# Graph attention with its score vector in a PSUM bank and a new order of work, and recurrent steps that take two gates and the high half first

**Profile.** One profiled execution on the slowest core, in us unless ns is written; L12 is line 12 of the kernel. 1 busy time (PEld: TensorE's weight loads), 2 busy tenths in 40 slices (PEclk: granted clock), 3 DMA queues, 4 the chain that ended last, 5 costly groups with the idle time before them and its releaser, 6 DMA issues.

```text
span 870.1 us, 12215 instructions
## 1 busy us (share of the span) xinstructions
PE 762.4 (88%) x3726; PEld 586.6 (67%) x3726; DVE 665.8 (77%) x1663; ACT 583.3 (67%) x1209; POOL 243.2 (28%) x737
## 2 busy tenths in 40 slices
PE   6999998989999999997588788889986956999986
PEld 4788887767779998876355555556664325777774
DVE  5888865888777887677989999966776565787773
ACT  4555554987776666655398888985664746777873
POOL 5645510000000000011554554325673013323320
PEclk9999999999999999999589999999999887999999
DMA  8400000000000000000000000001000000010101
GB/s 238 126 1 1 2 1 1 0 1 1 0 1 1 1 1 1 1 1 0 0 1 1 2 0 2 1 1 49 1 2 0 0 1 0 26 38 25 37 25 49
DMA packets 21466, 13.90 MB, mean 16 GB/s; under 512 B 749, under 2 KB 19866, under 8 KB 21402
## 3 DMA queue, kind: packets, MB, share of 16 engines
q1 hardware_dynamic: 21402, 13.13, 5.3%
HBM read 8.94 MB, written 4.19 MB: 15 GB/s over the span
## 4 chain that ended last, share of the span: by engine, by line
PE 50%; DVE 24%; ACT 16%; issue 6%; POOL 4%; DMA 0%; DVEq 0%; ACTq 0%; POOLq 0%
PE bank L296 12%; PE bank L298 11%; PE bank L297 11%; ACT scratch_f L897 6%; PE bank L687 6%; PE bank L774 4%; DVE scratch_r_words L1388 3%; DVE scratch_f L1259 3%; DVE scratch_f L1333 3%; PE bank L516 3%; ACT scratch_f L289 2%; PE bank L693 2%; DVE x_stream L1324 2%; ACT scratch_f L906 2%; DVE ln_stats L252 2%
## 5 line engine op out<-in xcount | busy, mean ns | idle before, releaser
L897 ACT ACTIVATE scratch_f<-bank,lstm_bias 128x512 f32<-128x512 f32 (+1 forms) x252 | 146.6, 639 | 23.3 <-DVE scratch_f L1259 15.7
L289 ACT ACTIVATE scratch_f<-x_stream,ln_bias,ln_rstd 128x128 f32<-128x128 f32 x256 | 104.8, 482 | 46.4 <-POOL ln_bias L281 46.4
L486 POOL TENSOR_TENSOR scratch_f<-col_hi,col_lo 128x512 f32<-128x512 f32 x16 | 34.9, 2179 | 315.8 <-DVE col_lo L1275 255.6
L687 PE MATMUL bank<-scratch_f 128*128 128x512 f32 (+3 forms) x256 | 95.0, 514 | 3.6 <-DVE scratch_f L1308 3.6
L296 PE MATMUL bank<-col_hi,scratch_r 128*128 128x512 f32 (+1 forms) x252 | 93.5, 371 | 4.7 <-ACT scratch_f L897 3.1
L296 PE MATMUL bank<-scratch_r 128*128 128x512 f32 (+4 forms) x224 | 85.0, 380 | 10.7 <-DVE state_lo L1275 7.3
L297 PE MATMUL bank<-col_lo,scratch_r 128*128 128x512 f32 (+1 forms) x252 | 92.9, 369 | 0.0
L298 PE MATMUL bank<-col_hi,scratch_r 128*128 128x512 f32 (+1 forms) x252 | 92.7, 368 | 0.0
L296 PE MATMUL bank<-adjT_hi,scratch_r 128*128 128x512 f32 x192 | 79.7, 415 | 8.9 <-DVE scratch_r L1409 6.0
L516 PE MATMUL bank<-ident,scratch_f 128*128 128x128 f32 x304 | 52.6, 302 | 38.3 <-ACT scratch_f L289 16.2
L946 ACT ACTIVATE scratch_f<-scratch_f,soft_bias 128x512 f32<-128x512 f32 (+3 forms) x128 | 80.7, 634 | 0.0
(11 more groups left out here) (187 smaller groups left out, 1879.2 us busy)
## 6 DMA issues: line engine op xcount, KB each, us to landing
x_stream<-in_x SPq DMA_DIRECT2D x16, 256.0 KB, 4.9
out_x<-x_stream SPq DMA_DIRECT2D x16, 256.0 KB, 2.3
adj_rows<-in_adj SPq DMA_DIRECT2D x2, 1024.0 KB, 5.7
scratch_f<-in_L_gnn_Whh SPq DMA_DIRECT2D x1, 768.0 KB, 9.6
scratch_f<-in_L_gnn_W SPq DMA_DIRECT2D x2, 128.0 KB, 2.3
scratch_f<-in_L_gnn_Wqkv SPq DMA_DIRECT2D x1, 192.0 KB, 2.7
scratch_f<-in_L_gnn_Wg SPq DMA_DIRECT2D x2, 64.0 KB, 5.2
gat_w<-in_L_gnn_W SPq DMA_DIRECT2D x1, 64.0 KB, 2.0
```

The costliest lines, as they stand in the source:

```text
L289: i = act.activation(N[:, st.ring(lag, ring), c, :], X[:, bass.ds(b, 1), c, :].rearrange("p o d -> p (o d)"), ACT.Relu, bias=nbias[:, r, c ...
L687: mm = pe.matmul(bank[7][:, t0:T], N[:, r, c, :], PT[:, c, t0:T], start=(c == 0), stop=(c == CH - 1))
L897: i = act.activation(tile_view(TG[:, k, g, :], p), tile_view(bank[4 * k + g], p), ACT.Tanh, bias=lstm_bias[:, p - 1, g:g + 1], scale=1.0 i ...
```

**Old kernel.**

| | before |
|---|---|
| time, median of 3 (lowest to highest) | 874.0 us (869.94 to 875.58) |
| profiled execution, its own time | 871.8 us |
| its span | 870.1 us |
| TensorE (PE) busy | 762.4 us, 88% |
| VectorE (DVE) busy | 665.8 us, 77% |
| ScalarE (ACT) busy | 583.3 us, 67% |
| GpSimd (POOL) busy | 243.2 us, 28% |
| granted TensorE clock, mean | 0.967 |

**Computes.**

```python
def lstm_last(Wih, Whh, bih, bhh, xs):           # gate order i, f, g, o; zero state
    def step(carry, x_t):
        h, c = carry
        g = x_t @ Wih.T + h @ Whh.T + bias
        i, f, gg, o = jnp.split(g, 4, axis=-1)
        c = sigmoid(f) * c + sigmoid(i) * tanh(gg)
        h = sigmoid(o) * tanh(c)
        return ((h, c), None)
# layer 1: two graph convolutions, then for p in 1..4 windows of p nodes go through
# lstm p and its last state replaces the last node of each window

def layer2(h, adj_matrix, W, a):                  # graph attention
    Wh = einsum('bnf,fo->bno', h, W)
    s1, s2 = Wh @ a[:Fout, 0], Wh @ a[Fout:, 0]
    e = s1[:, :, None] + s2[:, None, :]
    e = where(e >= 0, e, 0.2 * e)
    e = where(adj_matrix[None] == 0, -inf, e)
    return einsum('bij,bjo->bio', softmax(e), Wh)
# layer 3: graph convolution with two batch norms; layer 4: causal attention with adj as bias
```

**Patch.** In the graph attention stage the row vector of the score s1 is copied once to PSUM bank 6, and the reduction reads it there. The reduction moves from the end of VectorE's step to between its third and fourth row of scores; the copy of the transposed columns (NT) moves behind the fourth. TensorE attends and transposes the first two blocks of probabilities before it transposes the normed rows. ScalarE copies the first block of probabilities before its third and fourth leaky relu instead of between them. The transposed probabilities alternate between banks 4 and 5.

In the recurrent stage each state product waits for the high half alone, and for the low half only ahead of the first gate's third matmul. VectorE starts the product of two gates when these two are there, instead of three. The number of matmuls, activations and reductions is the same, but for the one copy to PSUM.

```diff
--- before.py
+++ after.py
@@ -302,7 +302,7 @@
 
         def pt_bank(s, c):
 
-            return bank[4 + c % 3 if s is gat else 5 + c % 2]
+            return bank[(4 if s is gat else 5) + c % 2]
 
         def z_kept(h, b):
 
@@ -323,6 +323,7 @@
         ahat_tmp = sem("ahat_tmp")
 
         gate_mm = sem("gate_mm")
+        pair_gates = sem("pair_gates")
         cell_gates = sem("cell_gates")
         all_gates = sem("all_gates")
         cell_parts = sem("cell_parts")
@@ -338,7 +339,7 @@
 
 
 
-        gat = attention_events("gat", "col t1 x_new t2 nt proj s1 u ne_top bias lrelu exp pt_mm pt_dve "
+        gat = attention_events("gat", "v1 col t1 x_new t2 nt proj s1 u ne_top bias lrelu exp pt_mm pt_dve "
                                "pt_act ag_mm ag out_mm rden final")
         att = attention_events("att", "col t1 x_new t2 nt_hi nt w_hi w_split proj qt_hi qt sc u bias exp pt_mm "
                                "pt_dve pt_act ag_mm ag out_mm rden final")
@@ -650,13 +651,16 @@
                             if s == 0:
                                 mm.then_inc(gate_mm, 1)
                         if s > 0:
-                            pe.wait_ge(h_split, q - 1)
-                            hs = (tile_view(STh[:, k, :], p), tile_view(STl[:, k, :], p))
+                            pe.wait_ge(h_hi, q - 1)
+                            hh, hl = tile_view(STh[:, k, :], p), tile_view(STl[:, k, :], p)
                             for g in gates:
                                 o = tile_view(bank[4 * k + g], p)
                                 gs = slice(g * P, (g + 1) * P)
-                                product(pe, o, (WHh[:, p - 2, gs], WHl[:, p - 2, gs]), hs, False,
-                                        True).then_inc(gate_mm, 1)
+                                pe.matmul(o, WHh[:, p - 2, gs], hh, start=False, stop=False)
+                                pe.matmul(o, WHl[:, p - 2, gs], hh, start=False, stop=False)
+                                if g == gates[0]:
+                                    pe.wait_ge(h_split, q - 1)
+                                pe.matmul(o, WHh[:, p - 2, gs], hl, start=False, stop=True).then_inc(gate_mm, 1)
             lstm_loop(pe, lstm_pair)
 
 
@@ -697,12 +701,7 @@
 
                 b = st.b(3)
                 pe.wait_ge(s["exp"], 4 * b + c + 1)
-                if s is gat:
-                    if c == 3:
-                        pe.wait_ge(s["pt_act"], 2 * b + 1)
-                    elif st.from_(3, 1):
-                        pe.wait_ge(s["pt_act"] if c == 2 else s["pt_dve"], 2 * b)
-                elif c >= 2:
+                if c >= 2:
                     pe.wait_ge(s["pt_act"] if c % 2 == 0 else s["pt_dve"], 2 * b + 1)
                 elif st.from_(3, 1):
                     pe.wait_ge(s["pt_act"] if c % 2 == 0 else s["pt_dve"], 2 * b)
@@ -714,13 +713,13 @@
             def gat_step(st):
                 if st.has(0):
                     back_to_rows(st, gat)
+                if st.has(4):
+                    attend(st, gat)
+                if st.has(3):
+                    probs_t(st, gat, 0)
+                    probs_t(st, gat, 1)
                 if st.has(1):
                     rows_to_col(st, gat, 1)
-                if st.has(4):
-                    attend(st, gat)
-                if st.has(3):
-                    probs_t(st, gat, 0)
-                    probs_t(st, gat, 1)
                 if st.has(4):
                     project_out(st, gat, gat_w[:, :])
                 if st.has(3):
@@ -896,6 +895,8 @@
                     act.wait_ge(gate_mm, base + n + 1)
                     i = act.activation(tile_view(TG[:, k, g, :], p), tile_view(bank[4 * k + g], p), ACT.Tanh,
                                        bias=lstm_bias[:, p - 1, g:g + 1], scale=1.0 if g == 2 else 0.5)
+                    if s > 0 and n == 1:
+                        i.then_inc(pair_gates, 1)
                     if n == len(order) - 2:
                         i.then_inc(cell_gates, 1)
                 i.then_inc(all_gates, 1)
@@ -975,11 +976,10 @@
                     lrelu_row(1)
                 if st.has(4):
                     attended(st, 4, gat)
+                if st.has(3):
+                    pt_copy(st, 3, 0, gat)
                 if st.has(2):
                     lrelu_row(2)
-                if st.has(3):
-                    pt_copy(st, 3, 0, gat)
-                if st.has(2):
                     lrelu_row(3)
                 if st.has(3):
                     pt_copy(st, 3, 2, gat)
@@ -1238,13 +1238,15 @@
                 q = SUB[p] + (r * p + s) * 2 + k
                 ti, tg, tf = (tile_view(TG[:, k, g, :], p) for g in (0, 2, 1))
                 cc = tile_view(CC[:, k, :], p)
-                dve.wait_ge(cell_gates, q + 1)
                 if s == 0:
+                    dve.wait_ge(cell_gates, q + 1)
                     dve.scalar_tensor_tensor(out=cc, in0=ti, scalar=1.0, in1=tg, op0=ALU.add,
                                              op1=ALU.mult).then_inc(cell_new, 1)
                     return
                 ta, tb = tile_view(TA, p), tile_view(TB, p)
+                dve.wait_ge(pair_gates, PARTS[p] + (r * (p - 1) + s - 1) * 2 + k + 1)
                 dve.scalar_tensor_tensor(out=ta, in0=ti, scalar=1.0, in1=tg, op0=ALU.add, op1=ALU.mult)
+                dve.wait_ge(cell_gates, q + 1)
                 dve.scalar_tensor_tensor(out=tb, in0=tf, scalar=1.0, in1=cc, op0=ALU.add,
                                          op1=ALU.mult).then_inc(cell_parts, 1)
 
@@ -1350,6 +1352,22 @@
                     ln_stats(dve, st, 0, 1)
                 if st.has(2):
                     u_row(1)
+                    u_row(2)
+                if st.has(1):
+                    b, r = st.b(1), st.ring(1, 2)
+                    dve.wait_ge(ln_normed, NB + b + 1)
+                    if st.from_(1, 1):
+                        dve.wait_ge(gat["s1"], b)
+                    else:
+                        dve.wait_ge(gat["v1"], 1)
+                    if st.from_(1, 2):
+                        dve.wait_ge(gat["lrelu"], 4 * b - 4)
+                    for c in range(CH):
+                        i = dve.tensor_tensor_reduce(NV[:, c, :], N[:, st.ring(1, 4), c, :], bank[6][:, 0:P], 1.0, 0.0,
+                                                     ALU.mult, ALU.add, s1[:, r, c:c + 1])
+                    i.then_inc(gat["s1"], 1)
+                if st.has(2):
+                    u_row(3)
                 if st.has(1):
                     b = st.b(1)
                     dve.wait_ge(gat["t2"], b + 1)
@@ -1357,8 +1375,6 @@
                         dve.wait_ge(gat["proj"], b)
                     dve.tensor_copy(NT, bank[1][:, :]).then_inc(gat["nt"], 1)
                 if st.has(2):
-                    u_row(2)
-                    u_row(3)
                     b, r = st.b(2), st.ring(2, 2)
                     dve.wait_ge(gat["s1"], b + 1)
                     dve.wait_ge(gat["u"], 4 * b + 4)
@@ -1377,17 +1393,6 @@
                     add_out(st, gat)
                 if st.has(3):
                     pt_copy(st, 3, gat)
-                if st.has(1):
-                    b, r = st.b(1), st.ring(1, 2)
-                    dve.wait_ge(ln_normed, NB + b + 1)
-                    if st.from_(1, 2):
-                        dve.wait_ge(gat["lrelu"], 4 * b - 4)
-                    if st.from_(1, 1):
-                        dve.wait_ge(gat["s1"], b)
-                    for c in range(CH):
-                        i = dve.tensor_tensor_reduce(NV[:, c, :], N[:, st.ring(1, 4), c, :], gat_v1_row[:, :], 1.0, 0.0, ALU.mult,
-                                                     ALU.add, s1[:, r, c:c + 1])
-                    i.then_inc(gat["s1"], 1)
             dve.wait_ge(h_split, SUB[SKIP + 1])
             for c in range(CH):
                 i = dve.tensor_tensor(loops[:, c, :], A[:, c, c * P:(c + 1) * P], ident[:, :], ALU.add)
@@ -1423,6 +1428,8 @@
                 if j == 0:
 
                     prepare(A_HAT)
+                    dve.wait_ge(ahat_tmp, 3)
+                    dve.tensor_copy(bank[6][:, 0:P], gat_v1_row[:, :]).then_inc(gat["v1"], 1)
                 if j == 1:
                     for g in A_HAT:
                         c = GROUPS[g][1]
```

More of the change, by code:

```diff
@@ L716, in gat_step @@
                     back_to_rows(st, gat)
-                if st.has(1):
-                    rows_to_col(st, gat, 1)
                 if st.has(4):
@@ L723, in gat_step @@
                     probs_t(st, gat, 1)
+                if st.has(1):
+                    rows_to_col(st, gat, 1)
                 if st.has(4):
@@ L977, in gat_step @@
                     attended(st, 4, gat)
-                if st.has(2):
-                    lrelu_row(2)
                 if st.has(3):
@@ L982, in gat_step @@
                 if st.has(2):
+                    lrelu_row(2)
                     lrelu_row(3)
```

**Effect.** The kernel now needs 2.7% less time.

The changed kernel takes 848.58 us (median of 4, 847.78 to 850.36) against 871.97 us for the kernel before in the same comparison: ratio 0.9733, 95% interval 0.9712 to 0.9754. The prediction said 855 us with a range of 845 to 864; it started from 874.0 us for the kernel before, so the saving it forecast was 19 us, and 23.4 us was measured.

A forecast was written before the change was run, and what follows sets the result against it. The prediction took VectorE to set the pace in graph attention and TensorE to nearly bound the recurrent stage. From 874 us it took 14 for attention and 5 for the recurrent stage: 855 us, range 845 to 864.

The forecast's parts named there:

- The stall: Graph attention: GpSimd's add holds up VectorE operations with two SBUF operands; one of four score reductions takes 2.20 us, its neighbour 0.28.
- The bank: Graph attention: with the score vector in PSUM the reduction's stall goes, and about 1.9 us of VectorE work a step.
- The strongest way to slower: Graph attention: PSUM operand does not free the reduction, two banks add 0.4 us to each of 16 steps; 880 us without recurrent gain.
- The step: Graph attention: a step falls from 10.13 us to an estimated 8.9 us, 1.2 less.
- The new TensorE order: Graph attention: transposes of normed rows leave the step's start; they and the first probabilities fill the wait for the attended copy.
- Twelve steps: Graph attention: about 12 steps show the stall, at 1.2 us less each, 14 us in all.
- The price of two probability banks: Graph attention: two probability banks make the third block wait for ScalarE's copy; no size given outside the slower case.
- The recurrent part: Recurrent stage: 5 us back, from 7.3 us of TensorE waits for the state's low half plus small waits on ScalarE.

**Why the prediction was right about the stall, wrong about what removed it, and short in its sizes.**

**What made the kernel faster.** Before, VectorE's score reduction in graph attention met GpSimd's add of the column halves once in each steady step and took about 2.2 us where 0.28 us is its length. Moving the reduction to another place in VectorE's step is enough to part them: with nothing else changed the kernel took 856.54 us instead of 871.74. The 64 reductions were busy for 34.0 us and are busy for 14.7 us in the changed kernel; the 19.4 us between are ten stalls of 1.9 us. With that VectorE stopped setting the pace (29.46 of 30 us busy before, 28.39 now), and the step fell from 10.13 to 8.40 us. The attention stretch, from the first VectorE operation behind the recurrent stage to the third layer's first statistics, got 18.8 us shorter; the move alone took 17.2 us off it. In its steady part the granted clock was 1.00 in both kernels. The recurrent stage gave the rest.

**The stall, said to be one of two SBUF operands beside the add: right.** With the reduction laid on purpose beside the add, the kernel took 868.65 us with the score vector in SBUF and 852.63 us with it in PSUM, and the stalled reduction took 1.88 us against 0.28. The Trainium skill says so on its page "SBUF — State Buffer", section "Who interferes with whom": a VectorE instruction with two SBUF inputs contends with a GpSimd instruction that reads SBUF, and whichever was issued second waits for the other. The traces agree, with these 1.88 and 0.28 us.

**The bank, said to remove it: right about what it can do, wrong about what did it.** The prediction named the bank first and the move second. With the changed kernel's reduction reading SBUF again the time was 848.40 us, the same as 848.58, and with the kernel before changed in nothing but the place of the reduction it was 856.54 us, 15.2 us less. The PSUM operand alone, in the old place, also removed the stall, but gave only 11.6 us (860.17). In the changed kernel the move has done the work already: the add ends 0.83 us before the first reduction. The strongest way to slower in the prediction, that a PSUM operand would not help and the time would be 880 us, overlooked just this: the move alone would have saved the gain.

**The step, said to be 8.9 us: 8.40.** This is the term that was mis-sized most. The prediction put the step half a microsecond above ScalarE's work, the fullest engine's, and there is hardly any wait left: in the steady stretch ScalarE was busy for 29.84 of 30 us and TensorE for 29.16. (Its 8.4 us for ScalarE is a third of 30 us, a little less than one step of 10.13; counted over whole steps ScalarE worked 8.50 us in a step before and works 8.36 now.) Which of the two engines holds the step at 8.40 us is not shown. ScalarE has only some 0.04 us to spare in a step, but the chain that ended last runs over TensorE and VectorE's copy of a probability block, in these largest pieces of one step:

```profile
488.36 3.62 PE bank L691 x8
491.98 0.87 PE bank L709 x8
...
494.08 0.61 DVE scratch_f L1310
...
494.83 0.63 PE bank L709 x4
495.46 0.86 PE bank L733 x2
...
496.76 3.62 PE bank L691 x8
```

With the reduction moved alone the step was 8.59 us, and with the PSUM operand alone it was 8.81 us, its chain running from ScalarE's layer norm to the transposes of the normed rows at the head of TensorE's step. In the new order these transposes come after the attention product, and ScalarE's layer norm is no longer on the chain.

**The new TensorE order, said to fill its waits: it does, for a small gain.** TensorE's waits for ScalarE's copy of the attended rows fell from 15.6 to 1.7 us and those for the layer norm from 16.2 to 9.4. The new orders of TensorE and ScalarE were not run by themselves. By the traces the attention stretch took 164.1 us with the move alone, 163.2 in the changed kernel with its reduction reading SBUF, and 162.5 in the changed kernel, so by these the new orders are worth 1 to 2 us. By the times, what is left over when the move (ratio 0.9838) and the recurrent part (0.9940) are multiplied, 0.9779 against 0.9733, is 4 us, but each of these ratios is known only to 0.2%, 2 us.

**Twelve steps, said to show the stall: ten did.** The count was high and the saving per step (1.2 us) low; 1.73 us in each of ten steps is 17 us, where the prediction had 14. The two errors partly cancel, which is luck.

**A term that was missed.** The mask of the adjacency (one VectorE operation on 128x2048 elements) took 3.13 us before, as it too met the add, and takes 1.22 us in the changed kernel, where the add starts when it has ended: 1.9 us of VectorE's time once. Only part of it reached the stage: counted from the stage's start, the next add comes at 22.2 us before and at 21.2 now. The PSUM operand does nothing for it: with the operand changed alone the mask still took 3.13 us. These two views, the timeline before and after, show it:

```profile
426.41 2.12 POOL L486 TENSOR_TENSOR scratch_f<-col_hi,col_lo 128x512 f32<-128x512 f32 x1 [1.00 <-PE bank L516]
426.48 3.13 DVE L1431 TENSOR_SCALAR adj_rows<-adj_rows 128x2048 f32<-128x2048 f32 x1
```

```profile
419.41 1.22 DVE L1438 TENSOR_SCALAR adj_rows<-adj_rows 128x2048 f32<-128x2048 f32 x1
420.64 2.12 POOL L487 TENSOR_TENSOR scratch_f<-col_hi,col_lo 128x512 f32<-128x512 f32 x1
```

**The price of two probability banks, said to be ScalarE's copy ahead of the third block: small, and elsewhere.** TensorE waits 0.22 us in a step, ahead of the fourth block and for VectorE's copy of the second; in all 4.3 us in 14 waits. The wait lies on the chain above, but as ScalarE is busy for all but 0.04 us of a step, the steady step can hardly be longer for it.

**The recurrent part, said to give 5 us: 5.6 by the times, 4 to 6 by the traces.** Alone it took the kernel from 871.74 to 866.14 us; the interval of that ratio (0.9917 to 0.9962) is 3.3 to 7.2 us. By the traces the stage ended at 408.2 us with it and at 413.9 before. But in the trace of before TensorE's granted clock was 0.57 from 376 to 380 us, and two kernels with the old recurrent part whose clock stayed at 1.00 there had the stage end at 412.3: against these the part gives 4.1 us. That the 5 us came out so near is in part luck. TensorE's waits for the high and low halves of the recurrent state fell from 7.3 to 2.8 us, as two matmuls run ahead of the low half, and these 4.5 us would be enough for all of the 4.1. How much VectorE's earlier start gives was not measured.

Sum of what was found by the traces: 18.8 + 5.9 - 0.7 = 24.0 us of span, 1.6 of them by the clock, against 19 forecast.

**What to carry to other kernels.**

Look for a group on VectorE whose mean is far above its median: one of four reductions at 2.2 us beside three at 0.28 is no slow operation but one that waits while it runs, and the busy share hides it. See what GpSimd does at that moment, and either move one of the two in its engine's order or feed VectorE one operand from PSUM. Either one ends the stall (15.2 us for the move alone here, 11.6 for the PSUM operand alone), and the move costs no bank. Once the stall is gone the next engine sets the pace, so count the saving up to that engine's own work and no further. And before a difference of a microsecond or two between two traces is put down to an edit, compare a stretch that the edit does not touch: here such a stretch differed by 1.6 us.

**What the runs showed of the hardware.**

The stall is not one of two operands alone. The mask operation above reads one SBUF operand and writes SBUF, 2048 elements in 1.22 us, and it was held up to 3.13 us by the add; the statistics, with one SBUF operand as well, were not (0.87 us for four beside the add and without it). And it works in both directions: in the kernel with the reduction moved alone the mask started first, and the add was the one to be held up, taking 3.13 us instead of 2.1.

```profile
424.42 1.22 DVE L1432 TENSOR_SCALAR adj_rows<-adj_rows 128x2048 f32<-128x2048 f32 x1
424.51 3.13 POOL L486 TENSOR_TENSOR scratch_f<-col_hi,col_lo 128x512 f32<-128x512 f32 x1
```

In these rows the engine that starts first keeps its length and the other pays with 1.0 to 1.9 us, whichever it is. The section "Who interferes with whom" of the Trainium skill's page "SBUF — State Buffer" has both: copies, casts and operations with a scalar can take the shared pair of ports in their fast modes, and the order of issue decides who blocks. The rows here, 3.13 and 1.22 us on either side, agree.

One stall of this kind is left in the changed kernel. At the end of the recurrent stage a VectorE product with two SBUF operands (128x512), which takes 0.69 us as a rule, meets an add of GpSimd (404.11 to 406.21) and ends only behind it:

```profile
404.86 1.90 DVE L1261 SCALAR_TENSOR_TENSOR scratch_f<-scratch_f 128x512 f32<-128x512 f32 x1 [0.77 <-ACT scratch_f L907]
```
